# A small write and a wait between the embedding gathers of a DLRM tower

## The edit

Behind each gather of the first 15 tiles GpSimd writes 16 floats in each partition of a small buffer (two buffers in turn), and waits until that write is done before it goes on. The 15 gathers of the last tile stay as they were. Nothing reads the buffer.

```diff
+PACES = [sum(GROUPS[:g]) for g in range(len(GROUPS))]
...
+        pace = sb("pace", [P, 2, SUB])
...
+        paced = sem("paced")
...
                         nc.gpsimd.indirect_dma_start(
                             emb[:, t, at:at + D], None, tables[f],
                             bass.IndirectOffsetOnAxis(ap=idx[:, t, f:f + 1], axis=0)
                         ).then_inc(done, 16)
+                        if t < LAST_TILE:
+
+                            nc.gpsimd.memset(pace[:, (t * len(LARGE) + PACES[g] + i) % 2, :], 0.0).then_inc(paced, 1)
+                            pool.wait_ge(paced, t * len(LARGE) + PACES[g] + i + 1)
```

## What the kernel has to compute

```python
e = jnp.stack([tbl_0[ids[:, 0]], ..., tbl_31[ids[:, 31]]], axis=1)   # (2048, 32, 16)
z = jnp.sum(e[:, row, :] * e[:, col, :], axis=2)                     # all pairs row < col: (2048, 496)
h = jnp.concatenate([z, dense_ctx], axis=1)                          # (2048, 512)
h = jnp.maximum(h @ W_top1 + b_top1, 0.0)                            # 512 x 512
h = jnp.maximum(h @ W_top2 + b_top2, 0.0)                            # 512 x 256
y = h @ W_top3                                                       # 256 x 1
```

## Where the time went without the edit

| | us |
|---|---|
| median of 3 runs | 597.59 (597.53 to 598.28) |
| the profiled execution's own time | 597.14 |
| its span, first to last instruction | 595.3 |
| TensorE matmul busy | 286.1 (48%) |
| VectorE busy | 250.2 (42%) |
| GpSimd busy | 236.0 (40%) |
| first and last gather, start | 3.0 and 310.9 |

### One profiled run, no edit

One profiled execution on the slowest core, in us unless ns is written; L12 is line 12 of the kernel. 1 busy time (PEld: TensorE's weight loads), 2 busy tenths in 40 slices (PEclk: granted clock), 3 DMA queues, 4 the chain that ended last, 5 costly groups with the idle time before them and its releaser, 6 DMA issues.

```text
span 595.3 us, 7424 instructions
## 1 busy us (share of the span) xinstructions
PE 286.1 (48%) x2748; PEld 264.7 (44%) x2748; DVE 250.2 (42%) x326; ACT 146.0 (25%) x311; POOL 236.0 (40%) x250
## 2 busy tenths in 40 slices
PE   3310010000000001000301399999999999999998
PEld 1200000000000001000300299999999999999987
DVE  6100100000000022000100299988888889988973
ACT  5100100000000021000000155555445544555222
POOL 6777777777777777777770000000000000000000
PEclk9555555555555555555555599999999999999999
DMA  6600100000000000000000011111100111010000
GB/s 155 191 7 7 44 7 7 7 7 7 7 7 8 7 7 6 6 6 6 6 6 1 0 41 39 39 40 38 38 27 12 37 38 38 38 38 1 2 2 1
DMA packets 19036, 14.51 MB, mean 24 GB/s; under 512 B 9727, under 2 KB 16461, under 8 KB 19022
## 3 DMA queue, kind: packets, MB, share of 16 engines
q1 hardware_dynamic: 10284, 11.69, 6.1%
q0 software_dynamic: 7680, 1.98, 3.3%
q10 hardware_dynamic: 1058, 0.66, 0.4%
HBM read 14.24 MB, written 0.08 MB: 24 GB/s over the span
## 4 chain that ended last, share of the span: by engine, by line
PE 44%; another core or an unknown queue 37%; issue 13%; DVE 3%; ACT 1%; SPq 1%; DMA 0%; ACTq 0%; DVEq 0%
PE bank L656 15%; PE bank L676 9%; PE bank L638 9%; PE bank L685 5%; PE bank L635 3%; PE bank L692 1%; DVE emb L463 1%; PE bank L773 1%; PE bank L621 1%; DVE mask L431 1%; DMA tab<-tbl 0%; DVE parts L449 0%; ACT bank L818 0%; DVE prod L473 0%
## 5 line engine op out<-in xcount | busy, mean ns | idle before, releaser
L363 POOL DMA_INDIRECT emb<-tbl,idx x240 | 234.8, 978 | 75.2 <-issue 74.2
L463 DVE TENSOR_REDUCE emb<-bank 128x480 f32 (+5 forms) x96 | 55.0, 588 | 314.0 <-remote 262.3
L638 PE MATMUL bank<-parts,onehot 125*128 125x160 bf16 (+1 forms) x816 | 88.3, 237 | 80.2 <-issue 80.2
L635 PE MATMUL bank<-far_ten,named_ten 100*128 100x160 bf16 x160 | 39.3, 246 | 162.4 <-issue 102.5
L638 PEld LDWEIGHTS bank<-parts,onehot 125*128 125x128 bf16 x816 | 66.9, 101 | 89.6 <-issue 89.2
L656 PE MATMUL bank<-ident,prod 128*128 128x128 f32 x768 | 98.9, 283 | 0.0
L482 DVE TENSOR_TENSOR prod<-emb,bank 128x1904 f32<-128x1904 f32 (+5 forms) x51 | 94.1, 1848 | 0.0
L656 PEld LDWEIGHTS bank<-ident,prod 128*128 128x128 f32 x768 | 92.7, 196 | 0.0
L635 PEld LDWEIGHTS bank<-far_ten,named_ten 100*128 (+1 forms) x160 | 16.2, 101 | 166.6 <-issue 134.0
L676 PE MATMUL bank<-zT,w_sb 128*128 128x128 f32 x480 | 63.6, 276 | 1.4 <-ACT zT L875 1.4
L676 PEld LDWEIGHTS bank<-zT,w_sb 128*128 128x128 f32 x480 | 58.2, 192 | 1.8 <-ACT zT L875 1.8
(11 more groups left out here) (71 smaller groups left out, 141.7 us busy)
## 6 DMA issues: line engine op xcount, KB each, us to landing
gids<-small_ids_f SPq DMA_DIRECT2D x16, 544.0 KB
emb<-tbl,idx POOLq DMA_INDIRECT x240
w_sb<-w SPq DMA_DIRECT2D x1, 1024.0 KB
w_sb<-w SPq DMA_DIRECT2D x1, 512.0 KB
tab<-tbl SPq DMA_DIRECT2D x7, 56.0 KB
tab<-tbl SPq DMA_DIRECT2D x5, 70.0 KB
tab<-tbl ACTq DMA_DIRECT2D x5, 70.0 KB
z_last<-dense SPq DMA_DIRECT2D x16, 8.0 KB
```

The source lines that it names most:

```text
L363: nc.gpsimd.indirect_dma_start(emb[:, t, at:at + D], None, tables[f], bass.IndirectOffsetOnAxis(ap=idx[:, t, f:f + 1], axis=0)).then_inc(d ...
L463: nc.vector.tensor_reduce(emb_at(t, SMALL_PLACE + first, n).rearrange("p a x -> p (a x)"), bank[:, from_bank, 0:width_of(r)].rearrange("p ...
L635: nc.tensor.matmul(look, named[0:rows, bass.ts(t, P)], far[0:rows, field * w:(field + 1) * w], start=True, stop=False)
L638: mm = nc.tensor.matmul(look, onehot[:, place, i, :], parts[:, k, CAND_AT[i] * D:CAND_AT[i + 1] * D], start=False, stop=(k == PARTS - 1))
```

## Expected

TensorE's lookups, crawling beside the gathers, were taken to set the end: gather train to 359 us, some 20 us of last-tile work, about 380 us, plus 25 us of leftover crawl and lower clock gave 405 us, range 375 to 530 us.

## On the chip

New time over old: 0.982, so faster.

| | us |
|---|---|
| before, median of 8 runs | 597.62 (597.37 to 598.28) |
| changed, median of 8 runs | 587.06 (584.50 to 588.93) |
| ratio | 0.982, 95% interval 0.980 to 0.984 |
| span of the profiled execution, before and changed | 595.3 and 586.0 |
| last gather starts, before and changed | 310.9 and 338.0 |

What follows compares the result with a forecast made beforehand.

Steps and rivals of the forecast that it cites:

- a crawl of TensorE beside the gathers: First tile's lookups until about 336 us: 2.8 us per small matmul; said to set the end, not the gathers as such.
- the write and its wait: Behind each paced gather: a memset of 16 floats and a wait on it, estimated at 0.25 us, 20% on the period.
- The sum for the end of the train: Last gathers on GpSimd: 3 + 225 x 1.5 + 15 x 1.25 = 359 us instead of 312.
- the edge: TensorE beside the gathers: 20% on the gather period is more than the overrun of some 8%, so the crawl can go.
- an overrun of 8%: Lag of 24 us after 240 gathers, read as backlog: something TensorE's completions share is overrun by 24/309, some 8%.
- The estimate of 405 us: Whole kernel: about 380 us if the crawl goes, plus 25 us for what probably stays of it.
- the work behind the last gather: After the last gather only the last tile's products, sums and layers remain, some 20 us.
- the 25 us added for a leftover of the crawl: Added to about 380 us, as part of the crawl and a lower granted clock between tiles probably stay.
- The rival that was put as the strongest: TensorE crawls whenever gathers run, at any spacing; end moves 56 us with the train, to 654 us; slower had chance 0.19.

Runs made afterwards that it cites:

- the free case: The changed kernel with one write of 256 floats in place of 16 behind each paced gather, one wait each; 394.38 us, ratio 0.659.

## Review

### Why the prediction was wrong

- The prediction said that a crawl of TensorE beside the gathers sets the end (one small matmul per 2.80 us, against 0.07 us when the gathers are over), and not the gathers themselves. That mechanism was right. With one write of 256 floats behind each gather in place of 16, the crawl is gone until the last 15 gathers, the last gather starts at 372.7 us, and the kernel takes 394.4 us, some 22 us more. The main cause of the measured 1.8% is that the change widened the spacing of the gathers too little to end the crawl. It only about halved it, from 2.80 us to 1.51 us for a small matmul of the first lookup.
- The term that was mis-sized is the write and its wait. The prediction took 0.25 us a gather, for a spacing of 1.50 us; measured are 0.10 us, for 1.35 us as a rule, and 1.41 us in the mean. It took the cost from the 0.36 us between the start of a write and the start of the instruction that waits for it, less something for the smaller size. But GpSimd idles 0.30 us behind each gather anyway, and the write and its wait (0.12 + 0.27 us) took that place. The right sum was 0.95 + 0.12 + 0.27 = 1.34 us in place of 0.94 + 0.30 = 1.24.
- The sum for the end of the train had a smaller fault: it builds on 1.25 us a gather. For the kernel before that gives 3 + 240 x 1.25 = 303 us and not the 312 us that it was set against, as many of its gathers from 220 us on start 1.40 us apart and the mean is 1.29 us.
- The second step that failed is the edge. From TensorE being slow for 24 us after the last gather, the prediction read an overrun of 8%, so that any spacing over some 1.35 us would do. With 1.44 us between starts (one write of 128 floats, 15% more than before) the kernel still took 505.9 us, and TensorE did about half of the work of the free case in the same time; with 1.55 us (256 floats) it took 394.4, with 1.52 and at times 1.86 us (two writes of 16 floats) 401.5 us. The lag told how long the crawl lasts, not how much room ends it.
- The estimate of 405 us for a spacing of 1.50 us is near what 1.52 and 1.55 us gave, in part by luck: the work behind the last gather was right (20 us, measured 22), but the 25 us added for a leftover of the crawl were not needed, while the train at 1.55 us ended 14 us later than the sum's. The range of 375 to 530 us did not hold the case that happened, a crawl that is halved and still fills the whole train.
- Where the 10.6 us came from: beside the longer train TensorE did nearly one more tile's work, worth 16.1 us. The train became 27 us longer, but most of that was hidden, since the crawl now ends within 6 us of the last gather's start instead of 25; the dense stage begins only some 6 us later than before. So VectorE's first product of tile 2 starts at 352.32 us in place of 361.56, 9.24 us earlier, and the span shrank by 9.3 us.
- The rival that was put as the strongest, a crawl at any spacing with an end near 654 us, did not happen: with the longer train TensorE also got further beside it, already at 0.10 us more spacing.
- It is not the number of writes and waits. With one write and one wait each, of 16, 128 and 256 floats, only the length of the write differs, and the kernel took 587.1, 505.9 and 394.4 us at 1.35, 1.44 and 1.55 us between starts; two writes and waits of 16 floats did about what one of 256 did. With all waits in a lump once a tile, a third as many at the same mean spacing of 1.40 us, it took 587.4 us. With the wait moved 16 gathers back, on no fresh write, the first tile's lookup went at 1.40 us a matmul and the kernel took 593.9 us, so a wait on a fresh write isn't needed for the crawl to ease.
- What is not shown is that the spacing does it all without waits: every kernel that freed TensorE also had GpSimd wait for each write, and none had 1.5 us between gathers without a wait. In the kernel with its waits in lumps three rounds of a lookup came at once, while GpSimd waited for 6.6 us, so pauses in which a backlog clears are not ruled out as the form in which spacing works.
- With gathers of half the rows, at the same mean spacing of 1.28 us, the crawl stayed at 2.80 us a matmul, so the rows and bytes don't make it. The number of DMA packets stayed too, and was not tested.

What passes through which shared part of the chip was not isolated. Every execution here also left a record of its spans and clock, so these runs can't tell whether the recording of instructions takes part in the hold. The Trainium skill, SBUF — State Buffer, section "SBUF: two separate sides", says that of the engines only VectorE and GpSimd share ports and that TensorE never waits on anyone there. No run here tests the ports by themselves. The traces show TensorE held beside GpSimd all the same, at 2.80 us a matmul; by that sentence of the Trainium skill it is not the engines' ports that they share, and these runs do not name what it is.

### What to carry to other kernels

When an engine crawls at an even pace far above its own instruction times while another one issues many small things, try the spacing of the issuer before its amount. Here 0.20 us more between gathers (1.35 to 1.55) was worth 193 us (587.1 to 394.4), although the issuer's own work grew. An instruction put on an engine that idles between instructions anyway can cost less than its time and its wait (here 0.10 us for 0.12 + 0.27); where that cost is the dose, measure the spacing that comes out. The gain is far from even in the dose: the first 0.10 us of spacing gave 10.6 us, the next 0.09 us gave 81 us, and another 0.11 us gave 112 us (587.1, 505.9 and 394.4 us at 1.35, 1.44 and 1.55), so a single small dose is no test of the idea.

### What the runs showed of the hardware that was not expected

- TensorE's records run ahead of what other engines see. In the kernel before, the lookups of tile 1's third round are recorded here,

```profile
253.32 0.29 PE L635 MATMUL bank<-far_ten,named_ten 100*128 100x160 bf16 x1 [27.57 <-DVE emb L463]
253.41 0.60 PE L638 MATMUL bank<-parts,onehot 125*128 125x160 bf16 x3
253.81 0.34 PE L635 MATMUL bank<-far_ten,named_ten 100*128 100x160 bf16 x1
253.94 0.60 PE L638 MATMUL bank<-parts,onehot 125*128 125x160 bf16 x3
```

and VectorE, which waits for them and nothing else, gets them 54 us later:

```profile
308.51 0.49 DVE L463 TENSOR_REDUCE emb<-bank 128x32 f32<-128x320 f32 x1 [19.70 <-remote]
```

The view of waits puts such time down to "remote", as it finds no instruction that ends there. VectorE's reads of the first tile's rounds are 33.6, 22.4, 22.4, 44.8 and 33.6 us apart for rounds of 12, 8, 8, 16 and 12 matmuls: 2.80 us each, to the hundredth. The traces don't tell whether the matmuls themselves are late or only the news of their end.

- The last 15 gathers are not paced, and the crawl comes back with them, but not at once. With 256 floats between the others, the first unpaced gather starts at 356.4 us. TensorE's records stay dense for some 12 us more, and then stand 1.4 to 2.1 us apart:

```profile
363.06 1.97 PE L664 MATMUL bank<-ident,prod 128*128 128x128 f32 x16
...
370.05 0.27 PE L664 MATMUL bank<-ident,prod 128*128 128x128 f32 x1 [1.04 <-issue]
372.16 0.37 PE L664 MATMUL bank<-ident,prod 128*128 128x128 f32 x1 [1.84 <-issue]
```

- GpSimd is held too, in steps of a similar size. Its waits for its own 16 floats are 0.27 us or, at times, 1.02 us long, and in the kernel before, without writes or waits, its gathers start 1.25 us or 1.40 us apart, a few 2.10 us:

```profile
267.49 1.10 POOL L363 DMA_INDIRECT emb<-tbl,idx  x1 [0.30 <-issue]
268.89 1.10 POOL L363 DMA_INDIRECT emb<-tbl,idx  x1 [0.30 <-issue]
```

TensorE's matmuls in the crawl are mostly 0.7, 1.4, 2.1 or 2.8 us apart. VectorE was not seen to be held: it ran its seven masks of 120 values at 224.17 us, in the crawl, within 1.79 us.
